# A selective-scan layer: softplus moved onto TensorE and ScalarE, and the collected y added inside TensorE's accumulation

## The diff under test

- softplus is written as max(z, 0) plus a correction. ScalarE makes |z| (da), max(z, 0) (dr), exp(-|z|) (de), its excess over SMALL (dq) and max(2|z| + 2 ln SMALL, 0) (da). TensorE adds three of these in PSUM by identity weights (`prep_small`, 3 matmuls), ScalarE takes exp and ln of it (`prep_near`, `prep_ln`), TensorE adds four terms (`prep_delta`, 4 matmuls), and ScalarE copies the sum to st. VectorE multiplies it by u (`prep_du`).
- y collected so far enters PSUM as one more matmul by the identity ahead of the states' sums (or x by a diagonal of Ds in direction 0), and ScalarE copies the total back; VectorE's `add_y` is gone.
- `sum_states` takes a whole k (4 groups) a call.
- GpSimd makes three halves of scan inputs a round instead of two, and VectorE two and a half instead of three.
- The order within each engine's round changes. On TensorE the tail and the first half of the convolution, which wait for bc_f (`m_free`), now stand ahead of the round's first `sum_states` and of `prep_small`; on ScalarE `prep_near` and `prep_ln` stand ahead of `decay(T, 0, 6)`.

```diff
-            wb = sb("wb", [P, 2, 2 * NG + NK + 1, CH], scope=s)
+            wb = sb("wb", [P, 2, 2 * NG + NK + 2, CH], scope=s)
...
+            log_small = sb("log_small", [P, 1], scope=s)
+            two_log_small = sb("two_log_small", [P, 1], scope=s)
+            neg_ident = sb("neg_ident", [P, P], scope=s)
+            skip_d = sb("skip_d", [P, P], scope=s)
+            neg_log = sb("neg_log", [P, P], scope=s)
...
-                        src = bc_dram[p:p + 1].rearrange("o (k j) l -> o j k l", j=NJ)[:, j, NK - 1:, :]
-                        sp.dma_start(at[:, BL:CN + NK, :], src.to_broadcast([DG, NK + 1, CH])).then_inc(w, 16)
+                        src = bc_dram[p:p + 1].rearrange("o (k j) l -> o j k l", j=NJ)[:, j, NK - 2:, :]
+                        sp.dma_start(at[:, BL:CN + NK, :], src.to_broadcast([DG, NK + 2, CH])).then_inc(w, 16)
...
+            def gathered(T, off):
+
+                q, c = T.q(off), T.chunk(off)
+                p = natural(q, c)
+                if q in (0, 2):
+                    return ya[:, bass.ds(p * CH, CH)], Y
+                return (ya[:].rearrange("p (h w) -> p w h", w=W)[:, bass.ds(p * 8, 8), :],
+                        Y.rearrange("p (w h) -> p w h", h=H))
...
-                def sum_states(T, off, s):
-
-                    pe.wait_ge(p_s, done(PAIRS, T.t(off), s))
-                    if s < 2:
+                def sum_states(T, off, k):
+
+                    pe.wait_ge(p_s, done(PAIRS, T.t(off), 2 * k + 1))
+                    if k == 0:
                         pe.wait_ge(yev, done(1, T.t(off - 1)))
-                    for i in (0, 1):
-                        g = 2 * (s % 2) + i
-                        mm = pe.matmul(y_ps[g * DG:(g + 1) * DG, 0:CH], sum_n[:], prod[:, s % 4, i, :],
-                                       start=(s < 2), stop=(s >= PAIRS - 2), tile_position=(0, g * DG))
+                        passing(pe, "pe")
+                        if T.q(off) == 0:
+                            pe.matmul(Y, skip_d[:], inputs(T, off), start=True, stop=False)
+                        else:
+                            past, y = gathered(T, off)
+                            pe.matmul(y, ident[:], past, start=True, stop=False)
+                    for g in range(NG):
+                        mm = pe.matmul(y_ps[g * DG:(g + 1) * DG, 0:CH], sum_n[:],
+                                       prod[:, (2 * k + g // 2) % 4, g % 2, :],
+                                       start=False, stop=(k == NK - 1), tile_position=(0, g * DG))
                     mm.then_inc(y_mm, 1)
+
+                def prep_small(T, off):
+                    t = T.t(off)
+                    pe.wait_ge(dt_r, done(1, t))
+                    pe.wait_ge(dt_u, done(1, t - 1))
+                    pe.matmul(S, ident[:], da[:], start=True, stop=False)
+                    pe.matmul(S, ident[:], de[:], start=False, stop=False)
+                    pe.matmul(S, neg_ident[:], dq[:], start=False, stop=True).then_inc(dt_w, 1)
+
+                def prep_delta(T, off):
+                    pe.wait_ge(dt_ln, done(1, T.t(off)))
+                    pe.matmul(S, neg_log[:], ones[:, 0:1].to_broadcast([P, CH]), start=True, stop=False)
+                    pe.matmul(S, ident[:], dq[:], start=False, stop=False)
+                    pe.matmul(S, ident[:], dr[:], start=False, stop=False)
+                    pe.matmul(S, ident[:], da[:], start=False, stop=True).then_inc(dt_mm, 1)
...
                 def body(T):
                     v, v1 = T.u * NC + T.c, (T.u + 1) * NC + T.c
                     spread_b(T, 0, 1)
+                    sum_states(T, -1, 2)
                     m_read(T)
                     x_made(T)
                     prep_z(T, 2)
-                    sum_states(T, -1, 6)
-                    sum_states(T, -1, 7)
+                    sum_states(T, -1, 3)
+                    prep_bc(T, 2)
                     spread_b(T, 0, 2)
-                    sum_states(T, 0, 0)
-                    prep_bc(T, 2)
-                    spread_b(T, 1, 0)
-                    sum_states(T, 0, 1)
-                    sum_states(T, 0, 2)
-                    if T.i == 2:
-                        conv(v1, T.c, (0, 1, 2), T)
-                    sum_states(T, 0, 3)
                     if T.i == 0:
                         pe.wait_ge(yev, done(1, T.t(-1)))
                         tail_mean(v, T.c, T)
                     if T.i == 1:
                         tail_var(v, T)
                     if T.i == 2:
-                        conv(v1, T.c, (3, 4, 5), T)
+                        conv(v1, T.c, (0, 1, 2), T)
                     if T.i == 3:
                         tail_out(v, T)
-                    sum_states(T, 0, 4)
-                    sum_states(T, 0, 5)
+                    sum_states(T, 0, 0)
+                    prep_small(T, 2)
+                    spread_b(T, 1, 0)
+                    if T.i == 2:
+                        conv(v1, T.c, (3, 4, 5), T)
+                    prep_delta(T, 2)
+                    sum_states(T, 0, 1)
...
                 def prep_z(T, off):
                     t, q = T.t(off), T.q(off)
                     act.wait_ge(z_mm, done(1, t))
-                    act.wait_ge(dt_p, done(1, t - 1))
+                    act.wait_ge(dt_mm, done(1, t - 1))
                     act.activation(da[:], M, ACT.Abs, bias=col("dt_b", q)).then_inc(z_abs, 1)
-                    act.wait_ge(dt_q, done(1, t - 1))
-                    act.activation(dr[:], M, ACT.Identity, bias=dt_shift[:, q:q + 1]).then_inc(z_x, 1)
+                    act.activation(dr[:], M, ACT.Relu, bias=col("dt_b", q)).then_inc(z_x, 1)
                     act.wait_ge(z_abs, done(1, t))
-                    act.activation(E, da[:], ACT.Exp, scale=-1.0).then_inc(dt_e, 1)
+                    act.activation(de[:], da[:], ACT.Exp, scale=-1.0).then_inc(dt_e, 1)
                 def prep_over(T, off):
                     t = T.t(off)
                     act.wait_ge(dt_e, done(1, t))
-                    act.wait_ge(dt_d, done(1, t - 1))
-                    act.activation(dq[:], E, ACT.Relu, bias=neg_small[:]).then_inc(dt_over, 1)
+                    act.activation(dq[:], de[:], ACT.Relu, bias=neg_small[:]).then_inc(dt_over, 1)
+
+                def prep_far(T, off):
+                    t = T.t(off)
+                    act.wait_ge(dt_e, done(1, t))
+                    act.activation(da[:], da[:], ACT.Relu, bias=two_log_small[:], scale=2.0).then_inc(dt_r, 1)
+
+                def prep_near(T, off):
+                    act.wait_ge(dt_w, done(1, T.t(off)))
+                    act.activation(da[:], S, ACT.Exp, bias=log_small[:], scale=-0.5).then_inc(dt_s, 1)
                 def prep_ln(T, off):
+                    act.wait_ge(dt_w, done(1, T.t(off)))
+                    act.activation(dq[:], dq[:], ACT.Ln, bias=one_small[:]).then_inc(dt_ln, 1)
+
+                def prep_delta(T, off):
                     t = T.t(off)
-                    act.wait_ge(dt_min, done(1, t))
-                    act.activation(da[:], dw[:], ACT.Exp, scale=-0.5).then_inc(dt_w, 1)
-                    act.wait_ge(dt_over, done(1, t))
-                    act.activation(E, dq[:], ACT.Ln, bias=one_small[:]).then_inc(dt_ln, 1)
+                    act.wait_ge(dt_mm, done(1, t))
+                    if off == 2:
+                        act.wait_ge(w_store, 32 * t)
+                    elif off == 1:
+                        act.wait_ge(w_store, 32)
+                    act.copy(st[:, 0, :], S).then_inc(dt_d, 1)
                 def prep_bc(T, off):
                     act.wait_ge(bc_mm, done(1, T.t(off)))
-                    act.wait_ge(bb_mm, done(NK - 1, T.t(off - 2), NK - 2))
+                    if off == 2:
+                        act.wait_ge(bb_mm, done(NK - 1, T.t(0), NK - 2))
                     act.copy(bcs[:, T.par(off), :], m_ps[0:2 * N, 0:CH]).then_inc(bc_f, 1)
...
+                def add_y(T, off):
+
+                    act.wait_ge(y_mm, done(NK, T.t(off), NK - 1))
+                    if T.q(off) == 0:
+                        act.wait_ge(l_yc, done(1, T.u * NC + T.chunk(off)))
+                    passing(act, "act")
+                    to, y = gathered(T, off)
+                    act.copy(to, y).then_inc(yev, 1)
+
...
                     v0, v = T.u * NC, T.u * NC + T.c
                     decay(T, 0, 2)
                     prep_z(T, 2)
-                    decay(T, 0, 3)
-                    prep_over(T, 2)
-                    carry(T, 0)
                     if T.i == 1:
                         tail_sq(v0, T.c)
                     if T.i == 3:
                         tail_affine(v, T.c)
+                    decay(T, 0, 3)
+                    carry(T, 0)
+                    add_y(T, -1)
                     decay(T, 0, 4)
+                    prep_over(T, 2)
+                    prep_far(T, 2)
                     prep_bc(T, 2)
                     decay(T, 0, 5)
                     carry(T, 1)
```

(147 more changed lines are left out.)

## What the kernel has to compute

```python
delta = softplus(einsum(dts, dt_W) + dt_b)          # (128 channels, 3136 positions)
def step(h, inp):
    d, u, Bv, Cv = inp
    dA = exp(d[..., None] * A)                       # 16 states a channel
    h = h * dA + (d * u)[..., None] * Bv[:, :, None, :]
    return (h, einsum('bkdn,bkn->bkd', h, Cv))
ys = ys + xs * Ds
y = ys[:, 0] + ys[:, 2, :, ::-1]                     # the four directions are summed,
y2 = ys[:, 1] + ys[:, 3, :, ::-1]                    # 1 and 3 run over the transposed image
y = y + transposed(y2)
y = layer_norm(y) @ out_W
```

## The kernel as it stood

| what | value |
|---|---|
| time, median of 3 | 27422.23 us (27388.32 to 27425.51) |
| the profiled execution: its time, its span | 27423.58 us, 27421.7 us |
| busy over the span: PE, DVE, ACT, POOL | 80%, 85%, 54%, 76% |
| 11000 to 16000 us, inside the scan stage: DVE, POOL, PE, ACT busy | 4848.18, 4789.80, 3780.94, 3101.58 of 5000 us |
| granted TensorE clock in that stretch | 0.72 of full |
| 12000 to 26000 us: number of scans, 8 to a round | 4641 |
| same stretch, GpSimd's two scan inputs a round (L1106) | 1160 x 2086 ns |
| same stretch, GpSimd's softplus parts (L1112, L1122, L1127), one each a round | 1134, 1134, 1129 to 1133 ns |
| same stretch, VectorE's dw (L1203), dq (L1207), y added (L1224, L1222) | 600, 658, 849 to 850, 655 to 656 ns |

### Profiler output for the unedited kernel

How to read it: one execution, slowest core, us unless ns; L and a number is a source line. 1 busy time by engine, 2 the same in 40 slices (tenths; PEclk the granted TensorE clock), 3 DMA queues, 4 the chain that set the end, 5 groups by cost and what they waited for, 6 DMA issues and landing times. The chain is left out here.

```text
span 27421.7 us, 290943 instructions
## 1 busy us (share of the span) xinstructions
PE 21834.4 (80%) x55856; PEld 5999.8 (22%) x55856; DVE 23276.7 (85%) x15613; ACT 14845.8 (54%) x28754; POOL 20974.6 (76%) x12348
## 2 busy tenths in 40 slices
PE   9999999877777777777777777777777777777778
PEld 3444444311111111111111111111111111111113
DVE  4444444499999999999999999999999999999995
ACT  2222222366666666666666666666666666666665
POOL 0000000299999999999999999999999999999995
PEclk9999999877777777777767777777777777777778
DMA  0000000176766767667677676766767667676675
GB/s 17 21 18 14 14 14 15 47 152 150 151 150 150 151 150 151 151 150 151 150 151 150 150 152 149 151 151 150 151 149 151 151 150 151 150 151 150 151 151 134
DMA packets 1992044, 3400.92 MB, mean 124 GB/s; under 512 B 156984, under 2 KB 1981816, under 8 KB 1981952
## 3 DMA queue, kind: packets, MB, share of 16 engines
q1 hardware_dynamic: 1990656, 3386.61, 56.5%
HBM read 2842.64 MB, written 543.20 MB: 123 GB/s over the span
## 5 line engine op out<-in xcount | busy, mean ns | idle before, releaser
L1188 DVE TENSOR_TENSOR_SCAN hb<-ex,hb 128x898 f32<-128x898 f32 x7168 | 14304.8, 2017 | 2.9 <-issue 1.8
L1096 POOL TENSOR_TENSOR prod<-hb,wb 128x896 f32<-128x896 f32 x7168 | 13725.6, 1926 | 713.2 <-DVE hb L1188 477.0
L959 ACT ACTIVATE ex<-wb,A 128x448 f32<-128x448 f32 x14340 | 8557.9, 628 | 7318.0 <-DVE hb L1188 6767.0
L803 PE MATMUL y_ps<-prod,sum_n 128*32 128x448 f32 x28704 | 7894.7, 759 | 4321.8 <-POOL prod L1096 3700.3
L1196 DVE TENSOR_TENSOR hb<-wb,d_ps 128x1792 f32<-128x1792 f32 x2689 | 5388.3, 2004 | 356.9 <-DMA wb<-scratch_bc 178.6
L793 PE MATMUL d_ps<-bcs,sel_b 32*128 32x448 f32 x5378 | 3954.9, 826 | 958.9 <-DVE hb L1196 853.5
L547 POOL TENSOR_TENSOR xh<-xc,rs 128x448 f32<-128x448 f32 x112 | 142.5, 1294 | 5111.0 <-ACT rs L500 5111.0
L1106 POOL TENSOR_TENSOR hb<-wb 128x896 f32<-128x896 f32 x1792 | 3738.2, 2086 | 0.0
L803 PEld LDWEIGHTS y_ps<-prod,sum_n 128*32 128x32 f32 x28704 | 1058.7, 125 | 10088.9 <-POOL prod L1096 7268.7
L516 ACT ACTIVATE pex<-pp 112x448 f32<-112x448 f32 x1568 | 851.6, 543 | 3609.2 <-PE pp L384 3575.0
L584 DVE TENSOR_TENSOR acc<-acc,pex 112x448 f32<-112x448 f32 x1512 | 959.6, 635 | 2047.2 <-ACT pex L516 2037.2
(11 more groups left out here) (146 smaller groups left out, 17875.8 us busy)
## 6 DMA issues: line engine op xcount, KB each, us to landing
wb<-scratch_dl SPq DMA_DIRECT2D x3588, 448.0 KB, 7.5
wb<-scratch_bc SPq DMA_DIRECT2D x3588, 280.0 KB, 11.8
scratch_dl<-st SPq DMA_DIRECT2D x898, 448.0 KB, 2.7
scratch_bc<-bcs SPq DMA_DIRECT2D x898, 56.0 KB, 2.5
xc_pad<-scratch_xn SPq DMA_DIRECT2D x34, 841.0 KB, 17.5
xc_pad<-scratch_xn SPq DMA_DIRECT2D x34, 840.8 KB, 19.9
xg<-in_x SPq DMA_DIRECT2D x9, 3136.0 KB, 10.2
scratch_xn<-xnp SPq DMA_DIRECT2D x8, 3364.0 KB, 9.5
```

Of the source, the lines that this page charges most:

```text
L803: mm = pe.matmul(y_ps[g * DG:(g + 1) * DG, 0:CH], sum_n[:], prod[:, s % 4, i, :], start=(s < 2), stop=(s >= PAIRS - 2), tile_position=(0, ...
L959: ins = act.activation(ex[:, s % 2, 512 * i + 63 * (1 - i):512 * i + 63 * (1 - i) + CH], wb[:, T.par(off), DL + g, :], ACT.Exp, scale=A[:, ...
L1096: pool.tensor_tensor(prod[:, s % 4, :, :], state(k)[:, g:g + 2, :], wb[:, T.par(), CN + k:CN + k + 1, :].to_broadcast([P, 2, CH]), ALU.mult)\
L1188: dve.tensor_tensor_scan(o, a, o, 0.0, ALU.mult, ALU.add).then_inc(h_s, 1)
```

## Expected

A new chain through TensorE inside each round was taken to outweigh the relief of VectorE and GpSimd: 896 x (25.9 - 24.1) adds about 1,600 us to 27,422, so 29,000 us, range 27,500 to 30,500.

## On the chip

Run time went up by 11.6%.

The changed kernel takes 30585.47 us (median of 4, 30563.13 to 30608.93) against 27423.87 us before: a ratio of 1.1156, 95% interval 1.1137 to 1.1176. It is slower by 3,162 us, and 85 us beyond the range that was given.

What follows compares the result with a forecast made beforehand.

Steps and rivals of the forecast that it cites:

- Relief of VectorE and GpSimd: Scan stage: VectorE loses about 3 us, gains 0.6, to about 22 us a round; GpSimd trades three products, to 22.2 us.
- The forecast saving of 1.6 us a round: Scan stage: if nothing else bound, 896 rounds would save about 1.6 us each.
- The chain through the tail, prep_small and decay 6: Inside a round: scan 6 waits through bc_f, TensorE's burst, prep_near; starts 10 us after scan 2, where VectorE needs 7.
- The size of the stall: Before scan 6: about 3 us a round, 4.5 with three convolution matmuls ahead, up to 7 at a low clock.
- above 0.72 but not full: TensorE's granted clock: rises as gaps shrink, making a round some 25.9 us instead of 25.3 at full clock.
- the row read as four groups' sums in 0.95 us: TensorE's burst behind bc_f: four groups' sums taken as 0.95 us alone, part of about 4.8 us at full clock.
- 22 + 3.4: Round length at full clock: 22 us plus a 3.4 us stall, given as 25.3 us.
- The way to be faster: Chain overlaps more than counted, GpSimd's 22.2 to 22.5 us sets the round: about 25,950 us; chance of faster 0.14.

Runs made afterwards that it cites:

- changed and reordered kernel: Changed kernel with TensorE's sums of k = 0 and prep_small ahead of tail and convolution, and sums of k = 1 ahead of second convolution part and prep_delta: 29148.73 us.

## Afterwards

### Why the prediction was wrong

**The main cause.** The changed kernel is slower because a round now waits, inside itself, for TensorE. On ScalarE the decay factors of scan 6 stand behind prep_near, the exp of the sum that prep_small makes. On TensorE prep_small, three matmuls, stands behind a tail or convolution that may start only when ScalarE's copy of B and C (bc_f) is done. VectorE waits 3753.9 us in 588 waits for it over 16000 us, 6.4 us a round. With only TensorE's order changed, the first sums and prep_small ahead of the tail, the same work took 29,081 us instead of 30,585. Behind this chain lies a second one: delta*u moved to the end of VectorE's round, from where a store and eight loads must be through before the next round's last scan input. It holds a round at about 26 us, where a round was 24.1 us before. Putting delta*u last in the kernel before the change, and nothing else, took 29,890 us instead of 27,425; putting it one scan earlier in the changed and reordered kernel gave back 806 us.

**Relief of VectorE and GpSimd: right in direction, VectorE's a little small.** Forecast about 22 and 22.2 us of work a round; measured 21.1 and 21.9 us busy, where 23.4 and 23.1 were before. The 22 comes from the round of 24.1 us; from the 23.4 us that VectorE was busy, less 3.1 and plus 0.6, it is 20.9. The forecast saving of 1.6 us a round goes with 22.5 us on GpSimd; with 22.2 it would be 1.9. A busy sum is only a lower bound for a round.

**The chain through the tail, prep_small and decay 6: right.** Every link was read from the order of instructions and is in the trace with the wait named for it; the copy of B and C ended 2.9 us after scan 2, as forecast. The Trainium skill, Trainium Architecture — The Big Picture, section Inside one NeuronCore, says that each engine has its own instruction stream and that engines meet only at semaphores. The trace agrees: ScalarE stood 6.48 us at a wait that belonged to prep_near, and decay 6 behind it started at 15344.47 us, 7 us after scan 4 had freed its slot.

**The size of the stall: the step that failed.** The prediction had 4.8 us from the copy to prep_near at full clock and 8 to 9 us at half, a stall of about 3.4 us at full clock and up to 7 us at a low one. It then weighed these by a mean clock "above 0.72 but not full", which left a stall of 3.9 us and a round of 25.9 us. The mean rose as forecast, from 0.72 to 0.83. But the mean is not the clock of the chain. In the round shown the granted clock was 0.51 over the first 5.3 us behind the copy, and 1.00 only for prep_small. The tail took 1.75 us, where one at full clock took 1.01. Between 12000 and 26000 us the granted clock of the 5.2 us behind the copy was below 0.6 in 433 of 506 rounds. So the chain takes 7.9 us in the round shown and the stall is 6.4 us on average, 2.5 us more than forecast. 2.5 us x 896 rounds is about 2,200 us, while the miss was 1,585, since the rest of the round came out at 21.3 us (27.7 less 6.4) and not 22. With four idle-time matmuls put into the wait, a round in which they ran at full clock had 5.3 us in place of 7.9 and a stall of 3.71. So 2.6 us of the chain are the clock's, and 0.5 us were missing from the 4.8 even at full clock. Over all rounds that kernel took 29,724 us, as the idle-time matmuls often ran past the copy. Two readings beside it moved the sum little: the row read as four groups' sums in 0.95 us holds two groups (x4), though four took 0.96 us too, and 22 + 3.4 is 25.4, not 25.3. The Trainium skill, TensorE: Matmul & The Clock Gate, Part 1, has it that "the default state is throttled, and activity releases the throttle"; the round shown agrees, with 0.50 in the wait, 0.51 in the matmuls right behind it and 1.00 in those that follow.

**The way to be faster: wrong.** It was said that if the chain overlapped more, GpSimd's 22.2 to 22.5 us would set the round, 25,950 us. It would not. With only the sums moved, scan 6 still waited 3.9 us a round, with prep_small moved too 2.1 us, and both kernels took 26.0 us a round. The prediction costed delta*u at 0.6 us and did not ask who waits for it. Before, GpSimd had it done well before the loads could go, which waited for the last product; in the new place it starts the loads. With delta*u ahead of scan 7, and the convolution behind prep_delta, the kernel took 28,343 us, against 29,149 us without these moves. In rounds without the convolution, where only delta*u and the copy that feeds it moved, the round fell from about 25.6 to 24.4 us.

**What stays open.** That last kernel still takes 918 us more than the kernel before. The loads took 17.3 us there in the round shown and 16.4 us with the old operands (3,136 KB a round against 2,912 KB, as GpSimd's third half scan input needs one more replicated row); in the reordered kernel before that move it was 17.6. These loads stand in the second chain, so 1.2 us x 896 rounds, about 1,100 us, is an estimate of what the larger operands cost once the first chain is gone. And rounds that hold the convolution took 27.2 us in the pair shown. No run took the larger loads away, so how much each of the two counts for is not shown.

### What to carry to other kernels

When work moves between engines, busy sums give a bound, and the loops give the time: for each moved result ask who waits for it, and follow that until it comes back to the same instruction one round later. A short operation at the wrong place of an engine's list can cost more than its own length: delta*u, 1.1 us on GpSimd, cost 2,465 us over 896 rounds, 2.8 us a round, when it was put last. A mean granted clock is no price for a chain: here it was 0.83 over the stretch and 0.51 over the chain's first 5.3 us. Take the clock of its own matmuls.

### What was not expected of the hardware

The head of the chain ran at the low clock level while the mean granted clock was higher than before the change (0.83 against 0.72). In the round shown the clock had already fallen before TensorE's wait of 3.88 us for the copy: a pair of matmuls that takes 1.01 us at full clock took 1.59 us ahead of the wait, behind an earlier wait of 2.04 us. The matmuls right behind the wait then took 1.75 to 2.00 us instead of about 1 us. Matmuls of no use, put into the wait, made the kernel faster by 861 us, although they ran at the low level themselves in some rounds (6.26 us instead of 3.27).
